# A plane with 16 zero columns per pair of groups for the deformable sampling, near blocks loaded once, a third band buffer and a wider cell

## The diff under test

A second plane, `spaced_dram`, holds each pair of groups as 16 channels, 16 zeros, 16 channels. It is blanked at the start, and each tile of the image is written to it with two more DMAs of 16-channel pieces. A stationary block of 32 columns of it is one group and the zeros beside it, so that the two groups of a pair are added into all 32 partitions of their place in PSUM. The sampled result is then 2 instead of 4 tiles of 256 columns, and the output projection has 2 instead of 4 products per half. Near blocks are loaded once for each image into 16 places (freed weights, and the end of a buffer of image 1), of 384 columns. The band has a third buffer, in the two images' work tiles, for the second quarter of image 1. A cell of `taps_dram` is 17 instead of 16 runs wide. The fixed orders of all engines are new.

```diff
-CELL = SLOTS * RUN
+CELL = (SLOTS + 1) * RUN
...
+SPACED = C + C // 2
...
     "sync":
-        "s S3 s5 W S5 W s S s W n W2 s2 W n W X2 W n W X W w2 X w n X w2 X w X2 x N x w2 x w2 x5",
+        "S3 s S4 s2 S W S s4 W X W2 s W2 s N W N X W2 X N X N W w2 X w2 X w n w n w n X w X2 x2 n w3 x6",
...
+        spaced_dram = dram("spaced_dram", [B, PADH, PADW, SPACED])
...
-        wout = sb("wout", [P, 4, C])
+        wout = sb("wout", [P, 2, C])
...
+        PLACE_OF = [0] * (4 * batches - 3) + [2, 0, 1]
...
-            return (1, 0) if (n, quarter) == (batches - 1, 3) else (0, 4 * n + quarter)
...
+            at = 4 * n + quarter
+            place = PLACE_OF[at]
+            return place, PLACE_OF[:at].count(place)
+
+        def band_at(place, pair):
+
+            if place < 2:
+                return bands[place][:, pair, :, :, :, :]
+            return image[pair].work[:, 0:WIDE // PAIRS].rearrange("p (b s g i) -> p b s g i", b=QB, s=PLACES, g=G)
...
-                if n < batches - 1:
-                    for pair in range(PAIRS):
-                        for turn, (j, _, _, _) in enumerate(BLOCKS[quarter // 2]):
-                            load_near(n, quarter % 2 * PAIRS + pair, j, near_of(n, quarter, pair, turn), s_bl[0])
 
             def near(n):
                 yield
-                if n == batches - 1:
-                    sp.wait_ge(s_oms[n], TILES)
-                    sp.wait_ge(s_imgw[n], 16 * TILES)
-                    for top in range(YB // QB):
-                        if top:
-                            yield
-                        for j in range(JB):
-                            load_near(n, top, j, freed[top * JB + j], s_near)
+                for m in range(batches):
+                    sp.wait_ge(s_oms[m], TILES)
+                sp.wait_ge(s_imgw[n], IMG_WRITES)
+                sp.wait_ge(s_counted[batches - 1], 1)
+                sp.wait_ge(s_imgw[batches - 1], IMG_WRITES)
+                for top in range(YB // QB):
+                    if top:
+                        yield
+                    wait(sp, s_s, 8 * n - 2 + 2 * (top // PAIRS) if n else 0)
+                    for j in range(JB):
+                        load_near(n, top, j, freed[top * JB + j], s_near[top // PAIRS])
...
+                    groups = m.big[:, t, :].rearrange("p (g e c) -> p g e c", e=2, c=CG)
+                    to = spaced_dram[f, R + t * TR:R + (t + 1) * TR, R:R + W, :].rearrange("y x (g e c) -> y x g e c", e=3, c=CG)
+                    for e in range(2):
+                        sp.dma_start(to[:, :, :, 2 * e, :], groups[:, :, e, :]).then_inc(s_imgw[f], 16)
...
-                                        g = 8 * part + 4 * c + s
-                                        o = ps[s * 32:s * 32 + CG, 6 + part, c * Q:(c + 1) * Q]\
+                                        at_c = (4 * part + s) * 3 * CG + e * CG
+                                        o = ps[s * 2 * CG:(s + 1) * 2 * CG, 6 + part, 0:Q]\
...
-                        for gq in range(4):
+                        for gq in range(2):
                             pe.matmul(o, wout[:, gq, half * P:(half + 1) * P], samp[:, gq, :], start=(gq == 0), stop=False)
...
+                if n == batches - 1:
+                    yield
+                    po.wait_ge(s_us[0], batches)
+                    for pair in range(PAIRS):
+                        for b, rest in ((0, slice(SPAN, P)), (1, slice(0, P - SPAN))):
+                            pool.memset(band_at(2, pair)[rest, b, :, :, :], 0.0).then_inc(s_blank_2, 1)
```

More of the change, by code:

```diff
@@ L121 @@
     "sync":
-        "s S3 s5 W S5 W s S s W n W2 s W n W X2 W n W X W w2 X w n X w2 X w X2 x N x w2 x w2 x5",
+        "S3 s S4 s2 S W S s4 W X W2 s W2 s N W N X W2 N X N W w2 X w2 X n w n w n X w X2 x2 n w3 x6",
     "tensor":
[3 rows of a table removed]
[3 rows of a table added]
     "vector":
[6 rows of a table removed]
[7 rows of a table added]
     "scalar":
-        "F2 f2 s S4 s3 S s S s S2 s S s S4 s5 S9 s S s S3 s3 S4 s3 S2 s5 S H2 s2 S H2 s2 W2 H s2 W2 H W2 s H W2 H2 W "
-        "s W H W2 h W3 L W h X h W X h W h w2 X2 h w2 h2 X w X w3 h X2 w4 h w2 x w2 x w2 x l x l x4",
+        "F2 f S f S2 s2 S2 s3 S2 s2 S2 s S s S3 s4 S6 s S3 s S3 s S s2 S4 s3 S2 s5 S H s H s H2 S s W s W H2 s2 W2 H "
+        "W2 H W2 s W H W s H W4 h W2 X h2 X W2 h2 w2 h X2 w4 X2 h2 w4 h w X L X w h w6 l x4 l x4",
     "gpsimd":
-        "F S f S3 W s2 S4 s S5 s9 S2 s S s2 P2 X w p2 x",
+        "W S F f S2 s2 S7 s S2 s3 S s6 S2 s S s P2 s X w p3 x",
 }
@@ L207, in build @@
         band = sb("band", [P, PAIRS, QB, PLACES, G, YI])
-        near_samp = sb("near_samp", [P, PAIRS * SEEN * C + 4 * Q])
+        near_samp = sb("near_samp", [P, TILES * C + 2 * Q])
         mixed = sb("mixed", [P, 2, C])
@@ L219, in build @@
         runs_i = sb("runs_i", [1, 2], I32)
-        NEAR = PAIRS * SEEN * C
         WIDE = PAIRS * QB * PLACES * RUN
         bands = [band[:, :, :, :, :, :], hats_spread[:, 0:WIDE].rearrange("p (a b s g i) -> p a b s g i", a=PAIRS, b=QB, s=PLACES, g=G)]
+        PLACE_OF = [0] * (4 * batches - 3) + [2, 0, 1]
         def band_of(n, quarter):
-            return (1, 0) if (n, quarter) == (batches - 1, 3) else (0, 4 * n + quarter)
-        samp = near_samp[:, NEAR:].rearrange("p (g n) -> p g n", g=4)
+            at = 4 * n + quarter
[5 more added lines that the diff above has]
+            return image[pair].work[:, 0:WIDE // PAIRS].rearrange("p (b s g i) -> p b s g i", b=QB, s=PLACES, g=G)
+        samp = near_samp[:, TILES * C:].rearrange("p (g n) -> p g n", g=2)
         w2x = early[:, 0:K * TAPS * P].rearrange("p (k t n) -> p k t n", k=K, t=TAPS)
@@ L332, in build @@
         s_blank = sem("s_band_blanked")
+        s_blank_2 = sem("s_third_band_blanked")
         s_x = per_image("s_x_loaded")
@@ L424, in build @@
         s_w2 = [[sem(f"s_tap_weight_rows_in_dram_{i}_{a}") for a in range(2)] for i in range(SETS)]
-        s_near = sem("s_last_image_near_loaded")
-        s_bl = [sem(f"s_band_and_image_loaded_{i}") for i in range(2)]
+        s_near = [sem(f"s_near_loaded_{i}") for i in range(2)]
+        s_bl = [sem(f"s_band_loaded_{i}") for i in range(3)]
         s_s = sem("s_sampled_psum")
@@ L434, in build @@
         N_FIRST, N_LOAD = 3, 5
+        IMG_WRITES = 3 * 16 * TILES
         ZEROED = 3 + 3 * batches
@@ L437, in build @@
         GAPS = 2 * SIDES * REACHED * CELLS // P
-        GAPS_AT_ONCE = 5
-        FILLS = -(-B * PIXELS * C // P // (2 * 3 * E * HG)) - (-GAPS // GAPS_AT_ONCE)
+        GAPS_AT_ONCE = 4
+        FILLS = sum(-(-B * PIXELS * n // P // (2 * 3 * E * HG)) for n in (C, SPACED)) - (-GAPS // GAPS_AT_ONCE)
         BAND_LOADS = 16 * PAIRS * SEEN * QB
-        PHASE_LOADS = BAND_LOADS + 16 * PAIRS * SEEN
         STORES = 16 * 2
@@ L489, in run, with near_of @@
                     next(of[taken[0]], None)
[L491 to L495, removed]
+        flat_wdw = wdw[:, :, :, :, :].rearrange("p s k t n -> p (s k t n)")
+        freed = [flat_wdw[:, i * SPACED:(i + 1) * SPACED] for i in range(6)]
+        freed += [wts[:, k, i * SPACED:(i + 1) * SPACED] for k in range(K) for i in range(2)]
+        freed += [rows[:, 0:SPACED]]
+        freed += [near_samp[:, i * SPACED:(i + 1) * SPACED] for i in range(5)]
+        def near_of(quarter, pair, turn):
             side, down = quarter // 2, quarter % 2
-            if n < batches - 1:
-                return near_samp[:, (pair * SEEN + turn) * C:(pair * SEEN + turn + 1) * C]
             return freed[(down * PAIRS + pair) * JB + BLOCKS[side][turn][0]]
@@ L511, in load_blocks @@
                                     [[ROW, REACHED], [CELL, BW], [1, (z - a) * RUN]])
-                    to = bands[place][b * YI * BW:b * YI * BW + SPAN, pair, b, at:at + z - a, :, :]
+                    to = band_at(place, pair)[b * YI * BW:b * YI * BW + SPAN, b, at:at + z - a, :, :]
                     eng.dma_start(to.rearrange("p s g i -> p (s g i)"), cells).then_inc(s_bl[place], 16)
@@ L521, in room_for_band @@
             place, before = band_of(n, quarter)
-            if before == 0:
+            if place == 2:
+                eng.wait_ge(s_blank_2, QB * PAIRS)
+            elif before == 0:
                 eng.wait_ge(s_blank, 4 if place else 2)
             else:
-                eng.wait_ge(s_s, 2 * before)
+                last = max(at for at in range(4 * n + quarter) if PLACE_OF[at] == place)
+                eng.wait_ge(s_s, 2 * last + 2)
         def rows_needed(eng, n, quarter):
@@ L553, in _ @@
             fills = 0
[L554 to L559, removed]
+            for planes in (img_dram, spaced_dram):
+                flat = planes.rearrange("s y x c -> (s y x c)").rearrange("(p n) -> p n", p=P)
+                total = flat.shape[1]
+                for a in range(0, total, width):
+                    n = min(width, total - a)
+                    sp.dma_start(flat[:, a:a + n], blank[:, 0:n]).then_inc(s_zeroed_dram, 16)
+                    fills += 1
```

(43 more changed lines are left out.)

## The computation

```python
x = x + _L0_conv_ref(_gn(x), ...)   # channel attention
x = x + _L1_conv_ref(_gn(x), ...)   # dynamic 3x3 weights
x = x + _L2_conv_ref(_gn(x), ...)   # depthwise, pointwise
x = x + _L3_conv_ref(_gn(x), ...)   # deformable
# in _L3_conv_ref, G = 16, P = 9:
xproj = inp @ in_w + in_b
x1 = gelu(layernorm(depthwise3x3(x) + dw_b))
offset = x1 @ off_w + off_b
mask = softmax((x1 @ mask_w + mask_b).reshape(N, H, W, G, P), -1)
# bilinear samples of xproj at 9 shifted points per group, weighted by mask:
samp = (v00 * (1 - wx) + v01 * wx) * (1 - wy) + (v10 * (1 - wx) + v11 * wx) * wy
out = einsum('hwpc,hwp->hwc', samp, m)
out = out @ out_w + out_b
```

## Baseline

| | |
|---|---|
| time, median of 3 | 619.88 us (617.29 to 620.35) |
| profiled execution: time, span of its slowest core | 621.63 us, 619.8 us |
| busy: TensorE, VectorE, ScalarE, GpSimd | 463.4, 418.4, 246.9, 97.1 us |
| DMA | 87,980 packets, 82.48 MB, 59,392 packets under 512 B |
| 330 to 413 us: VectorE busy, DMA share | 74.18 of 83 us, 0.59 |
| 440 to 520 us: TensorE and VectorE busy, DMA share | 65.94 and 55.96 of 80 us, 0.77 |
| 590 to 620 us: TensorE and VectorE busy, DMA share | 18.04 and 3.27 of 30 us, 0.36 |
| chain that ended last | PE 40%, DVE 22%, SyncE's queue 14%, DMA 9%, issue 8%, ACT 6% |

### One profiled run, no edit

How to read it: one execution, slowest core, us unless ns; L and a number is a source line. 1 busy time by engine, 2 the same in 40 slices (tenths; PEclk the granted TensorE clock), 3 DMA queues, 4 the chain that set the end, 5 groups by cost and what they waited for, 6 DMA issues and landing times.

```text
span 619.8 us, 9371 instructions; the slowest of 8 cores (602.0 to 619.8 us)
## 1 busy us (share of the span) xinstructions
PE 463.4 (75%) x3874; PEld 239.1 (39%) x3874; DVE 418.4 (68%) x623; ACT 246.9 (40%) x357; POOL 97.1 (16%) x63
## 2 busy tenths in 40 slices
PE   0698879656577398989569995487978787778575
PEld 0256422111122163445246432132646545245454
DVE  2301336999999795479695989999685785976110
ACT  0451422103021742456553634954666625324010
POOL 5100123344313100100101121030020002002100
PEclk9999998978876798888855887677897898989798
DMA  8999900000000000011104803788686869888661
GB/s 231 355 350 349 340 12 1 1 0 0 1 1 2 0 1 0 1 68 50 52 1 129 270 13 85 244 214 232 150 245 170 220 196 221 238 196 223 186 236 38
DMA packets 87980, 82.48 MB, mean 133 GB/s; under 512 B 59392, under 2 KB 69632, under 8 KB 87168
## 3 DMA queue, kind: packets, MB, share of 16 engines
q1 hardware_dynamic: 86256, 78.56, 43.3%
q10 hardware_dynamic: 1296, 2.75, 1.3%
q0 software_dynamic: 384, 0.56, 0.6%
HBM read 36.77 MB, written 45.09 MB: 132 GB/s over the span
## 4 chain that ended last, share of the span: by engine, by line
PE 40%; DVE 22%; SPq 14%; DMA 9%; issue 8%; ACT 6%; ACTq 1%; POOL 1%; POOLq 0%; DVEq 0%
PE ps L688 9%; SPq L513 8%; PE ps L904 5%; PE ps L935 4%; PE ps L820 4%; PE ps L949 3%; DMA near_samp<-img_dram 3%; PE ps L841 3%; PE ps L762 3%; SPq L631 3%; DVE work L1151 2%; PE ps L713 2%; DVE hats_spread L1468 2%; SPq L570 2%; DMA taps_dram<-partial 2%
## 5 line engine op out<-in xcount | busy, mean ns | idle before, releaser
L904 PE MATMUL ps<-hats_spread,cst 64*64 64x384 f32 (+1 forms) x504 | 66.7, 590 | 16.4 <-DVE hats_spread L1468 11.4
L904 PE MATMUL ps<-partial,cst 64*64 64x384 f32 (+1 forms) x252 | 57.8, 599 | 16.7 <-DVE big L1468 10.7
L762 PE MATMUL ps<-work,early_weights 64*64 64x512 f32 x288 | 47.1, 758 | 27.7 <-DVE near_samp L1151 11.8
L904 PEld LDWEIGHTS ps<-hats_spread,cst 64*64 64x64 f32 x504 | 23.9, 150 | 49.5 <-issue 28.7
L1468 DVE TENSOR_TENSOR hats_spread<-hats_spread 128x1344 f32<-128x1344 f32 x21 | 32.4, 1553 | 12.8 <-PE ps L904 12.7
L949 PE MATMUL ps<-near_samp,wout 128*128 128x256 f32 x128 | 34.5, 417 | 7.7 <-ACT near_samp L1807 7.7
L904 PEld LDWEIGHTS ps<-partial,cst 64*64 64x64 f32 x252 | 19.1, 154 | 49.1 <-issue 22.5
L1468 DVE TENSOR_TENSOR hats_spread<-xp_qx,hats_spread 128x1344 f32<-128x1344 f32 x21 | 32.1, 1551 | 4.2 <-issue 3.6
L762 PEld LDWEIGHTS ps<-work,early_weights 64*64 64x64 f32 x288 | 10.0, 155 | 62.5 <-DVE work L1151 18.6
L1159 DVE TENSOR_TENSOR work<-work 128x1024 f32<-128x1024 f32 x16 | 32.9, 2056 | 0.5
L1516 DVE SCALAR_TENSOR_TENSOR big<-ps,cols,big 128x256 f32<-128x256 f32 x8 | 3.5, 480 | 41.7 <-PE ps L950 41.7
(11 more groups left out here) (349 smaller groups left out, 992.7 us busy)
## 6 DMA issues: line engine op xcount, KB each, us to landing
band<-taps_dram SPq DMA_DIRECT2D x52, 288.0 KB
taps_dram<-hats_spread SPq DMA_DIRECT2D x10, 1280.0 KB, 18.4
taps_dram<-partial SPq DMA_DIRECT2D x52, 192.0 KB
taps_dram<-om SPq DMA_DIRECT2D x20, 192.0 KB, 5.5
near_samp<-img_dram SPq DMA_DIRECT2D x24, 128.0 KB
img_dram<-hats_spread SPq DMA_DIRECT2D x2, 1344.0 KB, 26.7
band<-taps_dram SPq DMA_DIRECT2D x26, 96.0 KB
weights<-weights_in SPq DMA_DIRECT2D x1, 1200.0 KB, 21.5
```

The costliest lines, as they stand in the source:

```text
L762: mm = pe.matmul(ps[g * SIDE:(g + 1) * SIDE, 4 + 2 * (i % 2) + h - 4 * f, :], w2x[rows_in, i // TAPS, i % TAPS, g * SIDE:(g + 1) * SIDE], ...
L904: mm = pe.matmul(ps[turned(x, a), 4 + a, to], ident[rows_in, rows_in], planes[rows_in, j, source], start=(k == 0 and j == 1), stop=(step = ...
```

## Forecast, written ahead of the run

The prediction took SyncE's queue, issuing band loads, near loads and tap rows in turn, to bound the sampling stage. It summed 620 - 23 (gains) + 11 (small writes) = 608 us, range 584 to 640.

## Measured

Change in run time: +2.3%.

The kernel after took 633.67 us (median of 4, 632.74 to 637.32), the kernel before 618.59 us beside it (616.79 to 620.35). The ratio is 1.023, with a 95% interval of 1.0192 to 1.0268: slower, where 608 us and "faster" had been forecast. Executions in which the cores of one die ran some per cent longer at a lower granted clock are left out of the ratios. One correction to the diff above: the new order of SyncE reads, in its middle part, `... N W N X W2 N X N W w2 X w2 X n w n w n X w X2 x2 n w3 x6`.

What follows compares the result with a forecast made beforehand.

Steps and rivals of the forecast that it cites:

- the price of the writes: Spaced-plane writes: 32 more transfers, taken as 2048 pieces of 64 bytes each, partly hidden, cost 11 us on the path.
- the gains: Sampling stage and output projection: fewer near loads, earlier last tap rows and halved projection save about 23 us.
- the rival with 640 us: Small packets at full 3.3 ns delay keys and tap rows by some 45 us; slower by over 0.5% had chance 0.32.
- What bounds the sampling stage: SyncE's queue: Around sampling, SyncE's queue sets the path, issuing band loads, near loads and tap rows one after another.
- Fewer near loads, and the smaller output projections of image 0's quarters: Three later quarters: about 13 us off, less 5 us for image 0's near loads; earlier projections save some 2 us.
- The last tap rows forward by 10 us: Image 1: its second quarter loads before the first is sampled; this and the freer queue bring these rows forward 10 us.
- The last output projection: Last quarter: the projection halves, so of its 3.68 and 1.73 us about 2.7 us go.
- The larger blanks at the start: Kernel start: the larger blanking lies where nothing waits, so no cost was counted.

## Afterwards

### Why the prediction missed

The prediction was wrong in its direction: it said 608 us, and the kernel after took 633.67 us against 618.59 us before it. The main cause of the measured outcome is that each tile of the projected image is also written to the new plane in pieces of 64 bytes. These writes hold SyncE's queue, and the first tap rows of image 0, which every engine soon needs, stand behind them. With the same transfers and bytes in pieces of 512 bytes, and nothing else changed (the channels then lie in the wrong places), the kernel took 612.5 us, 21.2 us less; in pieces of 128 bytes 618.9 us. With the small writes alone added to the kernel before, it took 712.7 instead of 618.7 us.

The forecast was 12 us faster and 15.1 us slower came. Of these 27 us, 10.2 are the price of the writes (forecast 11, measured 21.2) and 16.8 are the gains (forecast 23, measured 6.2). With the price of the writes put right alone, the sum would have been 2 us faster; with the gains put right alone, 5 us slower. That 633.67 us lies inside the stated range of 584 to 640 us says little, as the rival with 640 us combined a cost of 45 us with the full gains, and neither came.

Step by step:

- **What bounds the sampling stage: SyncE's queue.** Borne out, and further than it was said. The stop of all engines near 340 to 360 us comes from this one queue: the first tap rows of image 0 stood behind six tiles of image 1 and left at 349.5 instead of 331.1 us, and ScalarE, TensorE and VectorE each stood still for some 18 us. The same queue was not followed into the stage where the writes are issued.
- **The price of the small writes, put at 11 us on the path.** This step of the sum failed; it measured 21.2 us. The number of pieces was doubled by a slip (1024, not 2048, per transfer). The price of one piece, taken from tap-row transfers as at most 3.3 ns, was close: 7.27 us for the 2176 pieces of a tile is 3.34 ns. The writes of image 0 do not start near 288 us but are issued from 218 to 281 us, ahead of need, so that only image 1's count. What was missing was the step from there to the path. Six tiles in a row are 45 us of queue. ScalarE had completed the first tap rows at 318.1 us, 13.8 us earlier than before, so the queue kept them for 31.4 us. ScalarE needed their slot again at 337.6 us and stopped there, and the others behind it.
- **The strongest way to the other side, 640 us.** Its mechanism, tap rows delayed by the small pieces, is the one that came. Its size is not: the rows left 18.4 us later than before, not 45. That the time came within 7 us of its figure is luck: its cost of 45 us was 24 us too high and its gains 17 us, and the two errors nearly cancel.
- **The gains, put at 23 us.** This step failed too, in its mechanism as well as its size. With pieces of 512 bytes (large pieces, below), which takes away the price of the small ones but not the transfers themselves, the change is worth 618.7 - 612.5 = 6.2 us. As means of the eight cores of one execution each, this kernel is ahead of the kernel before by 9.2 us at image 0's first band load, by 9.4 us at image 1's, by 17.2 us at the last tap rows, and by 6.0 us at the end. So what is left at the end was won ahead of the first band load, where the forecast had put nothing; that part comes with the new order, in which the first tap rows are complete earlier, and it was not tried alone. The parts that were forecast lose, together, 3.2 us between there and the end:
  - **Fewer near loads, and the smaller output projections of image 0's quarters, put at about 10 us (13 - 5 + 2).** They gave 0.2 us: 109.1 us from the first band load of image 0 to that of image 1 before, 108.9 us with large pieces, 109.3 us in the kernel after. (The slowest core alone shows 113.5 and 110.0 us, but the cores of the kernel before lie between 107.1 and 113.5.) In this stretch 32 near loads held SyncE's queue for 22.8 us before, and 20 hold it for 17.1 us in the kernel after, as 12 of image 1's 16 are issued in it and no longer 8. What takes up the rest of the gain stays open.
  - **The last tap rows forward by 10 us through the third buffer and the freer queue.** They did come forward: from image 1's first band load they need 30.3 instead of 38.2 us. But 11.3 us are given back: 60.4 instead of 49.1 us remain to the end, with large and with small pieces, as the band of three quarters, not two, is loaded behind those rows. The step that failed is that an earlier last row would mean an earlier end. With large pieces GpSimd had blanked the buffer by 541.2 us and the load was issued at 554.2 us, so there the place in SyncE's fixed order kept it back and not the memory. The granted clock of this stretch is lower too (0.76 against 0.88 on the slowest cores), but TensorE is busy in it for 29.2 us against 30.3 before. No run moved the load forward.
  - **The last output projection, put at 2.7 us.** It took 1.13 and 0.86 us instead of 3.68 and 1.73, 3.4 us less. That it fits is partly luck: the 3.68 us ran at a granted clock of 0.56, the three others at 1.00, and eight products at 1.00 took 1.73 us. At one clock the gain is about 1.5 us.
- **The larger blanks at the start lie where nothing waits.** Not contradicted. No wait in the trace after points to them, but they were not tried alone. Nor was the wider cell.

The longer end is a place of the lost gain and not the cause of the slowdown: with the third buffer taken away again and nearly the old order at the end, the kernel was 7.6 us slower still (641.3 us), and with large pieces 6.1 us slower (618.6, one execution, against 612.5 us). With measured terms the sum closes by construction: 618.7 - 6.2 + 21.2 = 633.7 us.

Reading the profile, the section "What 'DMA-bound' means" of the page "Perfetto Trace Analysis" in the Trainium skill says that an issuing engine whose sequencer track is solid with DMA slices is a bound of its own, apart from the DMA engines. This case's traces agree: SyncE's queue is solid from 304.6 to 349.5 us while the DMA share is 0.45, and 0.42 where the small writes run alone.

### What to carry to other kernels

Count the pieces of a transfer as well as its bytes, and charge them to the queue that issues it: then look which transfers stand behind it in the same order, from when they are ready, and how many steps the other engines can go before they need those. A layout that saves matmuls by spacing the data pays for the spacing in pieces; here 64-byte pieces cost 21 us over 512-byte ones, and 128-byte pieces 3 to 6 us. A gain at one marker of the path is a gain in time only if nothing is moved behind that marker: here the last tap rows came 17 us earlier and the end 6 us. So a further buffer is worth no more than the place of its load in the order allows. And stages are better compared as means of all cores than on the slowest core alone, which here showed a gain of 3.5 us that the eight cores do not.

### What the runs showed of the hardware

- The time that three backed-up writes to DRAM of the same bytes hold the issuing queue grows by 2.4 to 2.7 ns per piece (2.8, 4.86 and 7.3 us for 384, 1152 and 2176 pieces), while the DMA engines show a mean busy share of 0.42 to 0.47 with the smallest. The wait is booked to the next transfer too: the image write of 128 pieces takes 2.92 us in the queue behind 64-byte pieces, 1.26 behind 128-byte ones and 0.69 behind 512-byte ones.
- With small pieces in flight TensorE and VectorE were busy 18.0 and 19.6 of 20 us, the same as in this window with 512-byte pieces.
- The same 32 small transfers cost 21 us in the new kernel's fixed order (against 512-byte pieces) and 94 us in the old kernel's (against none).
